# A graph network on one core: whole rows of x copied during the count, kept high one-hots, four slots of edge rows

## The diff under test

x comes a second time as an input `x_rows`, padded to the 132 columns of the table. A copy of 1,024 rows is now one piece on both sides, in 128 parts of 8 whole rows, and all 49 copies are issued in the count; before, 24 were issued there and 25 in the sort, each of 1,024 rows of 512 B into rows 528 B apart. The high one-hot tiles are written in the count into one tensor for all 196 tiles of edges, and the sort reads them there, at an address computed from the group; TensorE's transposes in the sort no longer wait for VectorE's one-hots of the same group. The sort's edge rows and their places have four slots, and its loops hold four groups. The final store of the node columns stays where it is in the program of SyncE, behind the loads.

```diff
-            sp.dma_start(x_table[bass.ds(g * n, n), 0:D], ins["x"][bass.ds(g * n, n), :]).then_inc(copied, 16)
+            sp.dma_start(x_table[bass.ds(g * n, n), :].rearrange("(p r) c -> p (r c)", p=P),
+                         ins["x_rows"][bass.ds(g * n, n), :].rearrange("(p r) c -> p (r c)", p=P)).then_inc(copied, 16)
...
-                        ring_loop(sp, COPIED_EARLY, 2, [(0, copy_x)])
-                        sp.wait_ge(copied, 16 * COPIED_EARLY)
+                        ring_loop(sp, NG, 2, [(0, copy_x)])
+                        sp.wait_ge(copied, 16 * NG)
-                            build_onehots(dve, onehot_hi, onehot_lo, g, s).then_inc(encoded, 1)
+                            build_high(dve, onehot_hi[:, bass.ds(g * J, J), :], g)
+                            build_low(dve, onehot_lo, g, s).then_inc(encoded, 1)
...
-                edge_in = phase.enter_context(nc.sbuf_tensor("sort_edge_in", [P, 2, J, ES_W], F32))
+                edge_in = phase.enter_context(nc.sbuf_tensor("sort_edge_in", [P, 4, J, ES_W], F32))
-                place_u = phase.enter_context(nc.sbuf_tensor("sort_place_u", [P, 2, J], U32))
+                place_u = phase.enter_context(nc.sbuf_tensor("sort_place_u", [P, 4, J], U32))
...
-                        def copy_x(g, k, s, first):
-                            if s == 0:
-                                copy_rows_of_x(sp, k + COPIED_EARLY, copied)
-                        ring_loop(sp, NG, 2, [(0, load_keys), (1, load_edges), (0, copy_x)])
-                        sp.wait_ge(copied, 16 * (NG - COPIED_EARLY))
+                        ring_loop(sp, NG, 4, [(0, half(load_keys)), (0, load_edges)])
...
-                        ring_loop(pool, NG, 2, [(2, scatter)])
+                        ring_loop(pool, NG, 4, [(2, scatter)])
-                            lookup_encode(dve, t, q, g, k, s, first, range(BY_VECTOR))
+                            if not first:
+                                dve.wait_ge(q["picked_done"], J * (g - 1))
+                                dve.wait_ge(q["counted"], g - 1)
+                            build_low(dve, t["onehot_lo"], g, s, range(BY_VECTOR)).then_inc(q["encoded"], 1)
...
-                        ring_loop(act, NG, 2, [(0, encode), (0, table), (0, take), (1, ready)])
+                        ring_loop(act, NG, 4, [(0, half(encode)), (0, half(table)), (0, half(take)), (1, ready)])
-                            lookup_turn(pe, t, q, turn_bank, g, k, s, first)
+                            if not (first and g == 0):
+                                pe.wait_ge(q["turned_ready"], g)
+                            turn_high(pe, t, q, turn_bank, g, s)
...
+        def turn_high(pe, t, q, bank, g, s):
             for a in range(J):
-                last = pe.transpose(bank[0:HI, :].bitcast(F16)[:, a * P:(a + 1) * P], t["onehot_hi"][:, s, a, :],
+                last = pe.transpose(bank[0:HI, :].bitcast(F16)[:, a * P:(a + 1) * P], high_tile(t, g, s, a),
                                     ident16[:, :])
```

More of the change, by code:

```diff
@@ L349, in setup, with build_high, build_low @@
                 end_phase()
-        def build_onehots(dve, onehot_hi, onehot_lo, g, s, tiles=range(J)):
-            dve.tensor_tensor(onehot_hi[:, s, :, :], iota_lo[:, 0:HI].unsqueeze(1).to_broadcast([P, J, HI]),
-                              hi_16[:, bass.ds(g * J, J)].unsqueeze(2).to_broadcast([P, J, HI]), ALU.is_equal)
+        def build_high(dve, into, g):
+            return dve.tensor_tensor(into, iota_lo[:, 0:HI].unsqueeze(1).to_broadcast([P, J, HI]),
+                                     hi_16[:, bass.ds(g * J, J)].unsqueeze(2).to_broadcast([P, J, HI]), ALU.is_equal)
+        def build_low(dve, onehot_lo, g, s, tiles=range(J)):
             for a in tiles:
@@ L358, in build_onehots, with count_destinations @@
             return last
-        COPIED_EARLY = NG // 2
+        def build_onehots(dve, onehot_hi, onehot_lo, g, s, tiles=range(J)):
+            build_high(dve, onehot_hi[:, s, :, :], g)
+            return build_low(dve, onehot_lo, g, s, tiles)
         def copy_rows_of_x(sp, g, copied):
             n = NODES // NG
-            sp.dma_start(x_table[bass.ds(g * n, n), 0:D], ins["x"][bass.ds(g * n, n), :]).then_inc(copied, 16)
-        def count_destinations():
+            sp.dma_start(x_table[bass.ds(g * n, n), :].rearrange("(p r) c -> p (r c)", p=P),
+                         ins["x_rows"][bass.ds(g * n, n), :].rearrange("(p r) c -> p (r c)", p=P)).then_inc(copied, 16)
+        def count_destinations(onehot_hi):
             encoded = sem("count_encoded")
@@ L374, in count_destinations @@
             with ExitStack() as phase:
-                onehot_hi = phase.enter_context(nc.sbuf_tensor("count_onehot_hi", [P, 2, J, HI], F16))
                 onehot_lo = phase.enter_context(nc.sbuf_tensor("count_onehot_lo", [P, 2, J, LO], F16))
@@ L397, in count @@
                             for a in range(J):
-                                last = pe.matmul(psum[7][0:HI, 0:LO], onehot_hi[:, s, a, :], onehot_lo[:, s, a, :],
+                                last = pe.matmul(psum[7][0:HI, 0:LO], onehot_hi[:, bass.ds(g * J + a, 1), :]
+                                                 .rearrange("p a h -> p (a h)"), onehot_lo[:, s, a, :],
                                                  start=(first and g == 0 and a == 0), stop=False,
@@ L408, in count_destinations, with lookup_tiles @@
                 end_phase()
-        def lookup_tiles(phase, name):
-            return {
-                "onehot_hi": phase.enter_context(nc.sbuf_tensor(name + "_onehot_hi", [P, 2, J, HI], F16)),
+        def lookup_tiles(phase, name, all_hi=None):
+            high = {"all_hi": all_hi} if all_hi is not None else {
+                "onehot_hi": phase.enter_context(nc.sbuf_tensor(name + "_onehot_hi", [P, 2, J, HI], F16))}
+            return high | {
                 "onehot_lo": phase.enter_context(nc.sbuf_tensor(name + "_onehot_lo", [P, 2, J, LO], F16)),
@@ L423, in lookup_tiles, with high_tile @@
             }
+        def high_tile(t, g, s, a):
+            if "all_hi" in t:
+                return t["all_hi"][:, bass.ds(g * J + a, 1), :].rearrange("p a h -> p (a h)")
+            return t["onehot_hi"][:, s, a, :]
         def lookup_semaphores(name):
@@ L469, in lookup_turn @@
                 pe.wait_ge(q["turned_ready"], g)
+            turn_high(pe, t, q, bank, g, s)
+        def turn_high(pe, t, q, bank, g, s):
             for a in range(J):
-                last = pe.transpose(bank[0:HI, :].bitcast(F16)[:, a * P:(a + 1) * P], t["onehot_hi"][:, s, a, :],
+                last = pe.transpose(bank[0:HI, :].bitcast(F16)[:, a * P:(a + 1) * P], high_tile(t, g, s, a),
                                     ident16[:, :])
@@ L478, in lookup_count @@
             for a in range(J):
-                last = pe.matmul(table_bank[0:HI, 0:LO], t["onehot_hi"][:, s, a, :], t["onehot_lo"][:, s, a, :],
+                last = pe.matmul(table_bank[0:HI, 0:LO], high_tile(t, g, s, a), t["onehot_lo"][:, s, a, :],
                                  start=False, stop=False, skip_group_check=True)
@@ L528, in repeats_semaphores, with sort_edges @@
             return {n: sem(f"{name}_{n}") for n in ("cols_taken", "dup_done", "dup_taken")}
-        def sort_edges():
+        def sort_edges(all_hi):
             q = lookup_semaphores("sort")
@@ L534, in sort_edges @@
             row_landed = sem2("sort_row_landed")
-            edges_landed = sem2("sort_edges_landed")
+            edges_landed = sem4("sort_edges_landed")
             kept = sem("sort_kept")
             place_ready = sem("sort_place_ready")
-            placed = sem2("sort_placed")
+            placed = sem4("sort_placed")
             nodes_vec = sem("sort_nodes_vec")
@@ L542, in sort_edges @@
             nodes_stored = sem("sort_nodes_stored")
-            copied = sem("sort_copied")
             encoded_act = sem("sort_encoded_act")
@@ L547, in sort_edges @@
             with ExitStack() as phase:
-                t = lookup_tiles(phase, "sort")
+                t = lookup_tiles(phase, "sort", all_hi)
                 r = repeats_tiles(phase, "sort")
                 key_row = phase.enter_context(nc.sbuf_tensor("sort_key_row", [P, 2, ROWS], I32))
-                edge_in = phase.enter_context(nc.sbuf_tensor("sort_edge_in", [P, 2, J, ES_W], F32))
+                edge_in = phase.enter_context(nc.sbuf_tensor("sort_edge_in", [P, 4, J, ES_W], F32))
                 place = phase.enter_context(nc.sbuf_tensor("sort_place", [P, 2, J], F32))
-                place_u = phase.enter_context(nc.sbuf_tensor("sort_place_u", [P, 2, J], U32))
+                place_u = phase.enter_context(nc.sbuf_tensor("sort_place_u", [P, 4, J], U32))
                 node_row = phase.enter_context(nc.sbuf_tensor("sort_node_row", [HI, LO], F32))
@@ L600, in scatter @@
                                                         edge_in[:, s, a, :], None).then_inc(placed[s], 16)
```

(14 more changed lines are left out.)

## The computation

```python
def reference(x, src, dst, edge_attr_128, edge_attr_50, ...weights):   # x 50000x128, 25000 edges, f32
    h = relu(layernorm(x)); x = x + sage(h)        # two SAGE convolutions, means over dst
    h = relu(layernorm(x)); x = x + edge_net(h)    # messages x[src] * silu-weights, summed over dst
    h = relu(layernorm(x)); x = x + edge_mlp(h)    # relu([x[dst], x[src], attr, u] @ W1), summed over dst
    h = relu(layernorm(x)); x = x + attention(h)   # softmax over the edges of one src
    return x
# every layer needs sums over the edges of one dst:
#   agg = segment_sum(x[src] * ..., dst, num_segments=50000)
```

## Baseline

| what | value |
|---|---|
| time, median of 3 (lowest to highest) | 3819.0 us (3807.01 to 3821.93) |
| profiled execution: its own time, its span | 3813.46 us, 3811.7 us |
| busy share of the span: TensorE, VectorE, ScalarE, GpSimd | 70%, 76%, 48%, 67% |
| first copy of x issued, first one-hot of the count | 20.93 us, 20.98 us |
| last one-hots of the count begin | 95.44 us |
| VectorE in the sort (200 to 250 us; 250 to 300; 300 to 350) | 43.12, 42.82, 43.39 us busy of 50 |
| TensorE in the same three | 32.55, 35.00, 37.22 us busy of 50, granted clock 0.94, 0.89, 0.86 |
| DMA share in the same three | 0.69, 0.71, 0.70 |
| 440 to 480 us | no engine busy, DMA share 1.89, 13 to 14 GB/s |

### Its profile

How to read it: one execution, slowest core, us unless ns; L and a number is a source line. 1 busy time by engine, 2 the same in 40 slices (tenths; PEclk the granted TensorE clock), 3 DMA queues, 4 the chain that set the end, 5 groups by cost and what they waited for, 6 DMA issues and landing times. The chain is left out here.

```text
span 3811.7 us, 61986 instructions
## 1 busy us (share of the span) xinstructions
PE 2654.5 (70%) x13260; PEld 2010.5 (53%) x13260; DVE 2894.5 (76%) x6864; ACT 1839.1 (48%) x4372; POOL 2567.7 (67%) x2374
## 2 busy tenths in 40 slices
PE   4666317767667777677888858888877888861554
PEld 1333116666667776555555536666654555540443
DVE  8888327777689999699999968888866667746554
ACT  0555226766555666467676744444444555540000
POOL 0466337777588888587888846777766777750777
PEclk9889659999978888787777779889888999985555
DMA  8666997777689999777777766777774555542554
GB/s 151 173 203 197 111 71 227 221 228 221 196 284 341 344 340 347 237 234 249 248 248 248 253 219 228 259 267 264 260 242 130 164 163 162 162 124 46 166 160 128
DMA packets 719687, 811.84 MB, mean 213 GB/s; under 512 B 239080, under 2 KB 434078, under 8 KB 719596
## 3 DMA queue, kind: packets, MB, share of 16 engines
q1 hardware_dynamic: 625292, 660.32, 58.0%
q0 software_dynamic: 69056, 150.30, 12.8%
q10 hardware_dynamic: 25248, 0.20, 0.7%
HBM read 440.93 MB, written 395.29 MB: 219 GB/s over the span
## 5 line engine op out<-in xcount | busy, mean ns | idle before, releaser
L236 POOL DMA_INDIRECT l_hs<-h_table,l_idx x392 | 403.2, 1029 | 167.8 <-issue 113.4
L2578 POOL DMA_INDIRECT out<-l_o,l_row x196 | 217.9, 1112 | 163.3 <-DVE l_o L2621 105.8
L236 POOL DMA_INDIRECT c_xs<-x_table,c_idx_a x196 | 184.9, 943 | 155.7 <-ACT c_idx_b L972 96.2
L598 POOL DMA_INDIRECT sorted_edges<-sort_edge_in,sort_place_u x196 | 199.0, 1015 | 134.8 <-DMA sort_edge_in<-edge_rows 60.6
L1876 POOL DMA_INDIRECT out<-l_ot,l_out_idx x196 | 218.6, 1115 | 68.5 <-issue 57.0
L2178 POOL DMA_INDIRECT by_source<-sc_line,sc_place_u x196 | 212.9, 1086 | 69.9 <-issue 67.5
L236 POOL DMA_INDIRECT c_ys<-y_table,c_idx x196 | 203.2, 1037 | 82.8 <-issue 47.7
L236 POOL DMA_INDIRECT sc_xs<-x_table,sc_idx x196 | 188.0, 959 | 76.7 <-issue 58.4
L236 POOL DMA_INDIRECT c_xd<-x_table,c_idx_b x196 | 185.8, 948 | 59.8 <-issue 59.1
L1325 PE MATMUL bank<-w_L_gnn_W2l,c_sums 128*128 128x128 f32 x392 | 134.0, 437 | 130.2 <-DVE c_sums L1202 130.2
L461 DVE CUSTOM_DVE_ANT_0 sc_picked<-bank,sc_onehot_lo 128x392 f32<-128x392 f32 x196 | 109.5, 566 | 136.0 <-PE bank L489 131.0
(11 more groups left out here) (346 smaller groups left out, 9395.0 us busy)
## 6 DMA issues: line engine op xcount, KB each, us to landing
c_xn<-x SPq DMA_DIRECT2D x196, 256.0 KB, 6.1
x_table<-l_x SPq DMA_DIRECT2D x147, 256.0 KB, 3.4
x_table<-x SPq DMA_DIRECT2D x49, 512.0 KB
y_table<-c_yn SPq DMA_DIRECT2D x98, 256.0 KB, 4.7
c_yn<-y_table SPq DMA_DIRECT2D x98, 256.0 KB
h_table<-c_hn SPq DMA_DIRECT2D x98, 256.0 KB, 6.9
x_bare<-c_xhn SPq DMA_DIRECT2D x98, 256.0 KB, 6.8
l_xn<-x_bare SPq DMA_DIRECT2D x98, 256.0 KB, 4.2
```

Of the source, the lines that this page charges most:

```text
L236: pool.indirect_dma_start(into[:, s, j, :], None, table_ap, bass.IndirectOffsetOnAxis(ap=idx[:, s, j:j + 1], axis=0)).then_inc(done, 16)
L598: pool.indirect_dma_start(sorted_edges, bass.IndirectOffsetOnAxis(ap=place_u[:, s, a:a + 1], axis=0), edge_in[:, s, a, :], None).then_inc( ...
L2578: pool.indirect_dma_start(out, bass.IndirectOffsetOnAxis(ap=row[:, s, j:j + 1], axis=0), o[:, s % 2, j, :], None).then_inc(written[s % 2], 16)
```

## Forecast, written ahead of the run

VectorE was taken to set the pace in the count and the sort, with the scatters as a floor below it in the sort. Sort -32, store -10 and count +8 gave -34 us, so 3785 us, between 3762 and 3812.

## Measured

The kernel now needs 0.92% less time.

| | before | after |
|---|---|---|
| time, median of 13 runs each (lowest to highest) | 3809.6 us (3798.7 to 3821.93) | 3778.4 us (3752.52 to 3788.43) |
| span of the profiled execution | 3811.7 us | 3774.3 us |
| first work of the sort's set-up (the scan) | 98.83 us | 105.39 us |
| first one-hot of the sort's groups | 109.16 us | 115.80 us |
| VectorE's last place | 422.68 us | 398.92 us |

The ratio after to before is 0.9908, 95% interval 0.9891 to 0.9925: about 35 us less (the two medians themselves are 31.2 us apart). The next stage begins 35.8 us earlier; behind the first load of the first convolution the profiled executions take 3283.9 and 3282.2 us, so nearly everything lies in the two changed stages.

What follows compares the result with a forecast made beforehand.

Steps and rivals of the forecast that it cites:

- 32 less in the sort: Sort's 49 groups: 6.40 us each falls to 5.75 us, 0.65 us a group, 32 us less.
- 10 less at the store: Behind the sort: the store of the node columns leaves about two groups earlier, 10 us less.
- 8 more in the count: Count: whole copy of x takes 77 to 98 us against about 76 available; growth 2 to 24 us, 8 taken.
- the wait that was said to bind: SyncE before the store: the edge-row load waits for scatters, two groups older with four slots; 10 us less.
- the one instruction: Sort, VectorE: the one-hot by high bits leaves every group, 693 ns, of which about 0.61 us is its own.
- The step that failed: Sort: loops of four groups instead of two halve the pause at the loop's turn, about 0.13 us a group.
- TensorE at its lower clock: Sort: TensorE may bind for some groups, so 5.75 us a group was taken instead of 5.66.
- The floor of the scatters: Sort: 199.0 us busy and 54.0 between issues over 49 groups set a floor of 5.2 us a group.
- pieces like the 2 KB packets of another stage: Count: 528 B rows taken eight at a time move at about 342 GB/s or somewhat below, 77 us, or 98 at 270.
- The case that was named as the strongest against the gain: Count: copy still moves at 196 GB/s, takes 135 us, count grows by 59 us, kernel ends at 3836 us.

## Afterwards

### Why the prediction came out right

The prediction was 3785 us, 34 us less, as 32 less in the sort, 10 less at the store and 8 more in the count. Measured were 3778.4 us, about 35 less, and in the traces 30.4 less, 12.1 less and 6.6 more. All three parts had nearly the right size, but the first is a sum of errors that cancel, which is luck, and in the second the wait that was said to bind no longer did.

**The main cause** is the one instruction that VectorE no longer executes in each of the sort's 49 groups. VectorE sets that stage's pace: it was busy for 43 of every 50 us before and after. Of two kernels that differ only in whether VectorE builds these one-hots again, both with the new copy and two slots, the one that does took 309.1 us for the groups and 3811.79 us in all, the other 281.5 and 3786.65. That is 27.6 us, 0.56 us a group. The same edit lets TensorE transpose without waiting for VectorE, but where VectorE builds them it had waited only 0.4 us in all for TensorE, so that can hardly have counted. The trace gives the instruction 0.69 us; the prediction took 0.61, the distance to the next one's start. Most of the small rest may lie in the low one-hots that follow it: with four slots each took 320 ns with it in front and 353 without, and VectorE builds two a group.

**The step that failed** was that loops of four groups instead of two would halve VectorE's pause at the loop's turn, worth 0.13 us a group, 6.4 us. The loops of SyncE, GpSimd and ScalarE were made four groups long, VectorE's and TensorE's were left at two, and the trace shows the same pause, 11.9 us before and 11.4 after. So the change doesn't make all loops of the sort four groups long, as its description has it; the line of VectorE's loop isn't in the diff at all. The error hid because the prediction also took off 0.09 us a group for TensorE at its lower clock, which was not needed (the granted clock in the sort was 0.90 before and 0.91 after, and VectorE waited 1.6 us for TensorE), 4.4 us in all, and left out the gain from taking the copies out of the sort. With the copy changed alone, the groups took 309.1 instead of 313.5 us, 4.5 us less: VectorE had waited 4.0 us for key rows, and without copies beside these loads it no longer did. The rest is the instruction, 27.6 us instead of 30, and the four slots, with which the groups took 1.6 us longer than with two, for a reason not shown. So the 30.4 us measured are, but for rounding, 27.6 + 4.5 - 1.6.

**The floor of the scatters**, the 5.2 us a group that the prediction worked out for GpSimd, did not bind: the groups take 5.78 us, and GpSimd waits for places. The strongest rival explanation, that four slots of edge rows freed GpSimd and so shortened the sort, is refuted twice: with four slots and the instruction back the groups took 310.3 us, with two slots and without it 281.5. GpSimd's 60.6 us of waiting for edge rows before looked like a cost. It was made by the copies of x, fell to 4.3 us when they left, and most of it had stood off the path.

**The store of the node columns** was said to leave about two groups earlier, 10 us less, because the load ahead of it would wait for scatters two groups older. It left 12.2 us ahead of VectorE's last place instead of 1.5 behind, 13.7 us, and took 1.6 us longer up to the next stage. With two slots again it was 1.8 us ahead, so the slots give 10.4 us, as was said. That is by the traces; in whole time the kernel with two slots, at 0.9906 of before, can't be told from the one with four, at 0.9908. The other 3.4 us were there already with the copy changed alone. The mechanism is one of program order: SyncE waits before its last loads, and the store behind them waits too, though the columns it stores had been ready since 116 us in the kernel after. But with four slots the wait is no longer the one for scatters, which fell from 214.1 us over the sort to 3.0. SyncE now waits 220.7 us at the loads of key rows, which have two slots, until VectorE has compared the keys of two groups earlier: the last key rows were loaded at 385.83 us, the last edge rows at 386.23 and the store at 386.76. That this wait ended about two groups earlier as well is not what the prediction had reasoned, and more slots for edge rows would by this trace bring nothing further. The Trainium skill, "DMA: Bandwidth & Descriptors", section "Anatomy of one DMA — SWDGE (gpsimd) path", says that a semaphore wait happens on the sequencer that issues a DMA, before it is dispatched, and the trace agrees: the store, with nothing left to wait for, is issued 0.5 us behind the load in both kernels.

**The copy** was said to take 77 to 98 us and to lengthen the count by 2 to 24 us, 8 likeliest. It moved at 332 GB/s against the 342 taken from another stage, and the sort's first work came 6.6 us later. (By its own figures the growth should have read 1 to 22 us: 77 to 98 less the 76 of the count.) Three more kernels with the same copy moved 324 to 326 GB/s, and their sort began 7.5 to 9.5 us later than before, so the 8 was well taken. The reason given, pieces like the 2 KB packets of another stage, doesn't fit: the packets of this copy carried about 33.8 KB. The case that was named as the strongest against the gain, a rate of still 196 GB/s, is what the form in rows of 512 B gives: 198 GB/s, and the sort's first work 43.9 us later. So the form of the copy did not earn the 35 us, but without it the move into the count costs by the trace more than all the rest brought: the next stage began at 501.37 us instead of 492.13 before. The whole time, 3826.5 us in one run, lies within the spread of the kernel before and can't confirm it.

What stays open is why the kernel with the new copy and four slots, in which VectorE builds the one-hots again, was 19 us faster than before in whole time, while its changed stages show 4.5. Over the six profiled executions the untouched stages took 3275.5 to 3289.3 us, so a single trace can't place such a difference. The time of the one instruction doesn't hang on this: in the groups of the sort it is 27.6 us with two slots and 27.2 with four.

### What to carry to other kernels

In a stage where one engine is busy nearly all the time, a gain is at most that engine's instruction, counted by the distance between starts, times the groups (here 0.56 of 0.61 us a group); waits of other engines in that stage, however long, are worth little until it is faster than they are. Read the engine's own loop in the code before crediting a change to it: an edit to the loops of three engines says nothing of the others. And where a long transfer ends a stage, ask which wait stands ahead of it in its engine's program; giving that wait two more slots brought 10 us here by the traces, with no instruction less. Then read again which wait binds, since here it had moved to another load with two slots.

### What the runs showed of the hardware

A copy within HBM went by the form of its pieces. Each copy of 528 KB, written as 128 parts of 8 rows, has both sides in one contiguous piece, and the trace has 1,099 packets for 18.59 MB, half of them under 512 B. The other 550 then carry about 33.8 KB each, a sixteenth of a copy (540,672 B / 16 = 33,792 B). If the 16 DMA engines shared the work evenly, a packet of 512 B took one of them an estimated 16 x 56 us / 21,802 = 41 ns, and the store's pieces of 16 B took 16 x 68.5 us / 50,176 = 22 ns each: a piece 32 times smaller in little more than half the time. The Trainium skill, "DMA: Bandwidth & Descriptors", section "Specifications", gives 512 B as the smallest transfer for line rate. The measurement differs for this copy: 196 to 198 GB/s with pieces of 512 B, 324 to 332 with the long ones. No run separates the length of the pieces from their places, 528 B apart on one side.

The overlap of the store with the last scatters cost little. It took 68.5, 70.8 and 71.0 us to landing in the three kernels with 12 to 13 us of the sort beside it, 69.1 and 69.2 us in the two with 1.8, and 66.9 in the kernel before.
